# Attention keys transposed on TensorE instead of by DMA, with maxima, phase-change loads and the last tile reordered, in an 8-core post-norm layer

**Trace summary.** The page is one execution under the profiler, slowest core; times in us unless marked ns, Lnnn a source line. Parts: engine busy times, 40 slices in busy tenths (PEclk is TensorE's granted clock), DMA queues, the critical chain, the costliest instruction groups (busy, mean ns, idle before and its releaser), DMA issues.

```text
span 2229.1 us, 31266 instructions; the slowest of 8 cores (2198.1 to 2229.1 us)
## 1 busy us (share of the span) xinstructions
PE 2058.3 (92%) x9520; PEld 903.4 (41%) x9520; DVE 854.3 (38%) x1304; ACT 756.7 (34%) x1238; POOL 540.1 (24%) x738
## 2 busy tenths in 40 slices
PE   4688888888999999997979999999999999999997
PEld 1233333333444444432434444444444444444443
DVE  1356655654666666664530202222022220222202
ACT  2335433446666566663203030310303103031130
POOL 3122212222222222222263005023050230502300
PEclk8899988988999999998999999999999999999999
DMA  9835436455344445447660724607245171451613
GB/s 155 138 96 155 120 91 157 144 163 146 98 134 139 134 142 144 139 147 204 182 210 20 181 84 114 169 24 183 78 119 164 29 185 71 123 161 29 179 30 122
DMA packets 222626, 284.39 MB, mean 128 GB/s; under 512 B 148097, under 2 KB 164610, under 8 KB 219378
## 3 DMA queue, kind: packets, MB, share of 16 engines
q1 hardware_dynamic: 218594, 261.18, 41.6%
q0 software_dynamic: 3872, 21.20, 5.9%
HBM read 215.44 MB, written 54.53 MB: 121 GB/s over the span
## 4 chain that ended last, share of the span: by engine, by line
PE 76%; DMA 8%; issue 5%; ACT 4%; DVE 3%; SPq 2%; POOL 2%; DVEq 0%; ACTq 0%; POOLq 0%
PE r L677 20%; PE r L632 9%; PE r L483 9%; PE r L535 7%; PE o L655 7%; PE r L655 7%; PE r L560 6%; DMA mem<-mem 6%; PE pt L655 3%; PE psc L655 3%; PE r L602 2%; PE o L581 1%; DMA wo_s<-mem 1%; SPq L257 1%; DVE cols L900 1%
## 5 line engine op out<-in xcount | busy, mean ns | idle before, releaser
L773 ACT ACTIVATE mem<-r,cols 128x512 bf16<-128x512 f32 x256 | 198.8, 777 | 798.4 <-PE r L677 798.4
L677 PE MATMUL r<-mem,wts 128*128 128x512 bf16 x2048 | 443.5, 379 | 0.6 <-ACT mem L773 0.6
L677 PEld LDWEIGHTS r<-mem,wts 128*128 128x128 bf16 x2048 | 200.3, 98 | 242.4 <-issue 1.0
L535 PE MATMUL r<-wts,mem 128*128 128x512 bf16 x1024 | 263.2, 403 | 1.1 <-ACT mem L725 1.1
L560 PE MATMUL r<-wts,mem 128*128 128x512 bf16 x1024 | 250.1, 388 | 14.3 <-ACT mem L734 14.3
L483 PE MATMUL r<-mem,wts 128*128 128x512 bf16 x1024 | 239.1, 388 | 5.5 <-DVE mem L800 3.5
L429 POOL TENSOR_SCALAR lnc<-lnc 128x1 f32<-128x1 f32 x64 | 33.9, 530 | 852.1 <-DVE lnc L912 852.1
L632 PE MATMUL r<-wts,mem 128*128 128x512 bf16 x1024 | 224.4, 381 | 11.1 <-DVE mem L931 11.1
L655 PE MATMUL o<-mem 128*128 128x512 bf16 x704 | 209.9, 379 | 0.8 <-DVE mem L949 0.8
L655 PE MATMUL r<-mem 128*128 128x512 bf16 x704 | 209.8, 379 | 0.8 <-DVE mem L949 0.8
L882 DVE SCALAR_TENSOR_TENSOR mem<-mem,cols,r 128x512 bf16<-128x512 bf16 x240 | 168.4, 743 | 100.3 <-PE r L602 100.2
(11 more groups left out here) (79 smaller groups left out, 2140.4 us busy)
## 6 DMA issues: line engine op xcount, KB each, us to landing
mem<-wpj_s SPq DMA_DIRECT2D x128, 512.0 KB, 3.9
mem<-WfcT SPq DMA_DIRECT2D x64, 512.0 KB, 4.3
mem<-WpjT SPq DMA_DIRECT2D x64, 512.0 KB, 4.3
og_s<-mem SPq DMA_DIRECT2D x128, 128.0 KB, 3.7
mem<-xin SPq DMA_DIRECT2D x32, 512.0 KB, 6.1
y<-mem SPq DMA_DIRECT2D x32, 512.0 KB, 4.3
mem<-Wo SPq DMA_DIRECT2D x16, 512.0 KB, 5.5
wfc_s<-mem SPq DMA_DIRECT2D x32, 256.0 KB, 2.6
```

What stands on the lines that cost most here:

```text
L535: mm = e.matmul(out=R[0][:], lhsT=x0[:, k * 512 + c * 128:k * 512 + (c + 1) * 128], rhs=wv[:, h * 4096 + k * 512:h * 4096 + (k + 1) * 512] ...
L677: mm = e.matmul(out=R[o % 2][:], lhsT=wfc[:, o * 1024 + k * 128:o * 1024 + (k + 1) * 128], rhs=x1T[:, k * 512:(k + 1) * 512], start=(k == ...
L773: e.activation(out=h1[:, o * 512:(o + 1) * 512], in_=R[o % 2][:], func=AF.Gelu, scale=col(C_SF), bias=col(C_BFC + o)).then_inc(s["ac_h"], 1)
```

**Starting point.**

- time, median of 3: 2227.43 us (2224.25 to 2235.09)
- the profiled execution's own time: 2230.6 us
- its span on the slowest core: 2229.1 us (cores 2198.1 to 2229.1)
- PE (TensorE matmul) busy: 2058.3 us, 92%
- DVE (VectorE) busy: 854.3 us, 38%
- ACT (ScalarE) busy: 756.7 us, 34%
- POOL (GpSimd) busy: 540.1 us, 24%
- mean granted TensorE clock, slowest core: 0.967

**Reference program.**

```python
# attention, per head, chunk by chunk (S is the state)
gk = log_sigmoid(h @ Wgk1 @ Wgk2 + bgk2) / 16;  b = cumsum(gk) in the chunk
q_g, k_intra, k_state = q*exp(b)*scale, k*exp(-b), k*exp(b_last - b)
o = tril(q_g @ k_intra.T) @ v + q_g @ S
S = S * exp(b_last) + k_state.T @ v
attn = (o * rsqrt(mean(o*o) + eps) * g_norm_w * silu(h @ Wg)) @ Wo
x = layernorm(x + attn)
# feed-forward
def fake_quant_weight(w):
    scale = max(abs(w)) / 127
    return clip(round(w / scale), -128, 127) * scale
def qat_lora_linear(x, W, b, A, B):
    return x @ fake_quant_weight(W).T + b + 2 * (x @ A.T) @ B.T
h = gelu(qat_lora_linear(x, W_fc, b_fc, A_fc, B_fc))
x = layernorm(x + qat_lora_linear(h, W_proj, b_proj, A_proj, B_proj))
```

**Change tried.**

- Keys: two TensorE transposes per step write `ks` of a chunk to PSUM, right after the scores, and VectorE copies the result to `kt`. The transposing DMA, its wait and the third buffers of `ks` and `kt` go.
- Maxima: the 64 pieces for maxima and the 21 for copies are dealt out by a new plan, at most two maxima in a step and one in a step with q and k or right behind one. They stand before `k_out` in VectorE's order, and the two halves of `q_out` stand around the output product.
- Phase change: `Wo` comes in eight parts over steps 118 to 125, and loads of `og` and `x` are spread over steps 115 to 126 and interleaved behind them.
- Last tile: the second half of its `proj` takes one token block at a time, with the weights loaded whole into `wts`, and the second layer norm follows block by block, with the last store in two halves.

```diff
-P_AMP, P_WO, P_BF, P_BP, P_QF, P_QP, P_END = 32, 64, 80, 84, 85, 117, 149
-
...
+N_PC, N_Q = 21, 64
+
+
+def piece_plan():
+
+    kinds, steps = [], {g: [] for g in range(NS + 2)}
+
+    def put(g, kind, n):
+        steps[g].append(len(kinds))
+        kinds.append((kind, n))
+
+    free = [g for g in range(NS) if g not in T1_AT and g != 13][-N_Q:]
+    maxima = [("af", n) for n in range(32)] + [("ap", n) for n in range(32)]
+    copies = [("wo", n) for n in range(16)] + [("bf", n) for n in range(4)] + [("bp", 0)]
+    ready = {}
+    for g in range(10, free[0]):
+        if g in QK_AT:
+            for _ in range(2):
+                if copies and g >= ready.get(copies[0][0], 0) and copies[0][0] != "bf" \
+                        or copies and copies[0][0] == "bf" and g >= ready.get("bf", NS):
+                    if copies[0][0] != "bp" or g >= ready.get("bp", NS):
+                        put(g, *copies.pop(0))
+        for _ in range(1 if g in QK_AT or g - 1 in QK_AT else 2):
+            if maxima:
+                kind, n = maxima.pop(0)
+                put(g, kind, n)
+                if n == 31:
+                    ready["bf" if kind == "af" else "bp"] = g + 3
+    assert not maxima and not copies, (maxima, copies)
+    for n, g in enumerate(free):
+        put(g, "qf" if n < 32 else "qp", n % 32)
+    return kinds, steps
+
+
+KINDS, PIECES = piece_plan()
+STEP_OF = {KINDS[p]: g for g in PIECES for p in PIECES[g]}
+P_END = len(KINDS)
+
+
+def upto(p, kinds):
+
+    return sum(1 for kind, _ in KINDS[:p + 1] if kind in kinds)
 
 
 def quantised(g):
 
-    return next((p for p in PIECES[g] if p >= P_QF), None)
+    return next((p for p in PIECES[g] if KINDS[p][0] in ("qf", "qp")), None)
+
+
+def q_number(p):
+
+    return upto(p, ("qf", "qp")) - 1
 
 
 def qk_before(g):
...
-def stores(p):
-
-    return sum(1 for i in range(p % 2, p + 1, 2) if P_WO <= i < P_BF or i >= P_QF)
+    if KINDS[p][0] in ("af", "ap"):
+        return "ve_am", upto(p, ("af", "ap"))
+    if KINDS[p][0] in ("wo", "bf", "bp"):
+        return "ac_pc", upto(p, ("wo", "bf", "bp"))
+    return "ve_mg", 2 * upto(p, ("qf", "qp"))
+
+
+def out_slot(p):
+
+    n = upto(p, ("wo", "qf", "qp"))
+    return (n - 1) % 2, (n + 1) // 2
 
...
-        ks = [mem[:, 28672 + i * 256:28672 + (i + 1) * 256] for i in range(3)]
-        kt = [mem[:, 35328 + i * 256:35328 + (i + 1) * 256] for i in range(3)]
+        ks = [mem[:, 28672 + i * 256:28672 + (i + 1) * 256] for i in range(2)]
+        kt = [mem[:, 29184 + i * 256:29184 + (i + 1) * 256] for i in range(2)]
...
+        wpl = wts[:, 0:16384]
...
         PB = [R[2], R[3], O[0], O[1], psc, pt]
+        pkt = pt[:, 0:128].bitcast(BF16)
 
...
-                if g < NS:
-                    e.wait_ge(s["gp_ks"], g + 1)
-                    if g >= 3:
-                        e.wait_ge(s["pe_kv"], 2 * g - 4)
-                    e.dma_start_transpose(out=kt[g % 3].rearrange("p (o n) -> p o n", n=128),
-                                          in_=ks[g % 3]).then_inc(s["kd%d" % (g % 3)], 16)
                 for p in PIECES[g]:
                     store_piece(p)
...
-                if g == 119:
-                    e.wait_ge(s["pe_qk"], 128)
-                    for i in range(2):
-                        e.wait_ge(s["qs%d" % i], 16 * stores(P_BF - 2 + i))
-                    e.dma_start(out=wo, in_=wo_s[:, :]).then_inc(s["wo_l"], 16)
-                if g == 114:
+                if 118 <= g < 126:
+                    i = g - 118
+                    if i == 0:
+                        e.wait_ge(s["pe_qk"], 128)
+                        for j in range(2):
+                            e.wait_ge(s["qs%d" % j], 16 * 8)
+                    e.dma_start(out=wo[:, i * 2048:(i + 1) * 2048],
+                                in_=wo_s[:, i * 2048:(i + 1) * 2048]).then_inc(s["wo_l"], 16)
+                if g == 115 or g == 117:
                     e.wait_ge(s["pe_g"], 112)
-                    load_x(1, 0)
-                    load_x(1, 1)
-                if g == 122:
+                    load_x(1, (g - 115) // 2)
+                if g == 122 or g == 126:
                     e.wait_ge(s["pe_o"], 120)
                     e.wait_ge(s["gp_ks"], 120)
-                    load_x(0, 0)
-                    load_x(0, 2)
-                if g == 120:
+                    load_x(0, (g - 122) // 2)
+                if 119 <= g < 127 and g % 2 == 1:
+                    j = (g - 119) // 2
                     e.wait_ge(s["ve_q"], 128)
                     for i in range(4):
                         e.wait_ge(s["so%d" % i], 16 * 4)
-                    for j in range(4):
-                        load_og(0, j)
+                    load_og(0, j)
...
                 e.wait_ge(s["so%d" % i], 16 * 32)
-            for j in range(4):
-                load_og(1, j)
+            load_og(1, 0)
+            load_og(1, 1)
+            e.wait_ge(s["pe_g"], NS)
+            load_x(1, 2)
+            load_og(1, 2)
+            load_x(1, 3)
+            load_og(1, 3)
             sem, val = used(P_END - 1)
             e.wait_ge(s[sem], val)
             e.dma_start(out=bpj, in_=w["bpj"][:, :]).then_inc(s["bpj_l"], 16)
-            e.wait_ge(s["pe_g"], NS)
-            load_x(1, 2)
-            load_x(1, 3)
             for i in range(2):
-                e.wait_ge(s["qs%d" % i], 16 * stores(P_END - 2 + i))
+                e.wait_ge(s["qs%d" % i], 16 * 40)
...
                 load_ring(m)
             for t in range(NT):
-                for m in range(16 * t + 4, min(16 * t + 20, 16 * NT)):
+                for m in range(16 * t + 4, min(16 * t + 20, 16 * NT - 8)):
...
                 for j in range(4):
-                    e.wait_ge(s["ve_y"], 4 * t + j + 1)
-                    e.dma_start(out=yv[:, 4 * t + j, :], in_=xr[t % 2][:, j * 1024:(j + 1) * 1024]
-                                ).then_inc(s["ys_%d%d" % (t % 2, j)], 16)
+                    for dh in range(2 if (t, j) == (NT - 1, 3) else 1):
+                        n = 1024 if (t, j) != (NT - 1, 3) else 512
+                        e.wait_ge(s["ve_y"], 4 * t + j + dh + 1)
+                        e.dma_start(out=yv[:, 4 * t + j, dh * n:(dh + 1) * n],
+                                    in_=xr[t % 2][:, j * 1024 + dh * n:j * 1024 + (dh + 1) * n]
+                                    ).then_inc(s["ys_%d%d" % (t % 2, j)], 16)
+                if t == NT - 2:
+                    e.wait_ge(s["pe_wo"], 8 * NT)
+                    for i in range(4):
+                        e.dma_start(out=wpl[:, i * 4096:(i + 1) * 4096],
+                                    in_=wpj_s[:, 16384 + i * 4096:16384 + (i + 1) * 4096]).then_inc(s["wpl"], 16)
                 if t + 2 < NT:
                     for j in range(4):
                         e.wait_ge(s["ys_%d%d" % (t % 2, j)], 16 * (t // 2 + 1))
                         load_x(t + 2, j)
             for i in range(2):
                 for j in range(4):
-                    e.wait_ge(s["ys_%d%d" % (i, j)], 16 * (NT // 2))
+                    e.wait_ge(s["ys_%d%d" % (i, j)], 16 * (NT // 2 + (i == 1 and j == 3)))
 
         @block.gpsimd
...
                 e.wait_ge(s["ve_q"], 16 * t + 4 * h + 4)
-                if g >= 3:
-                    e.wait_ge(s["kd%d" % (g % 3)], 16 * (g // 3))
+                if g >= 2:
+                    e.wait_ge(s["pe_kt"], g - 1)
                 for oo in range(2):
                     o = 2 * h + oo
                     ce = C_EL + (t % 2) * 32 + o * 4 + c
-                    kk = e.tensor_scalar(out=ks[g % 3][:, oo * 128:(oo + 1) * 128],
+                    kk = e.tensor_scalar(out=ks[g % 2][:, oo * 128:(oo + 1) * 128],
...
                     mm.then_inc(s["pe_sc"], 1)
+                    e.wait_ge(s["gp_ks"], g + 1)
+                    if g >= 1:
+                        e.wait_ge(s["ve_kt"], g)
+                    for d in range(2):
+                        mm = e.transpose(out=pkt[:, d * 128:(d + 1) * 128],
+                                         in_=ks[g % 2][:, d * 128:(d + 1) * 128], identity=ident[:])
+                    mm.then_inc(s["pe_kt"], 1)
                 if u >= 0:
                     tu, cu, hu = tch(u)
...
                              stop=True).then_inc(s["pe_o"], 1)
-                    e.wait_ge(s["kd%d" % (u % 3)], 16 * (u // 3 + 1))
+                    e.wait_ge(s["ve_kt"], u + 1)
                     for d in range(2):
                         if pq is not None:
-                            e.wait_ge(s["ve_mg"], 2 * (pq - P_QF) + d + 1)
...
                             e.wait_ge(s["ve_st"], 2 * u - 1 + d)
-                        e.matmul(out=R[2 + d][:], lhsT=kt[u % 3][:, d * 128:(d + 1) * 128], rhs=vt[u % 3],
+                        e.matmul(out=R[2 + d][:], lhsT=kt[u % 2][:, d * 128:(d + 1) * 128], rhs=vt[u % 3],
...
                     if t == 0 and i == 0:
-                        e.wait_ge(s["wo_l"], 16)
+                        e.wait_ge(s["wo_l"], 16 * 8)
```

(146 more changed lines are left out.)

40 lines of the change are left out of this document (10 added, 30 removed).

**Effect.** The kernel now needs 5.4% less time.

The kernel after takes 2111.94 us (median) against 2231.2 us for the kernel before on the same chip: a ratio of 0.9463, 95% interval 0.9433 to 0.9493, 119.3 us less. The prediction was 2124 us with a range of 2090 to 2165. Now and then an execution of any of these kernels takes longer, with a lower granted clock on the cores of one die (2245.8 us in one of the four behind this median), and comparisons leave it out.

What follows compares the result with a forecast made beforehand. It took TensorE to bound both phases, standing still in between in the first 500 us and at the phase change. Gains summed as 100 - 25 + 20 + 8 = 103 us, giving 2124 us, between 2090 and 2165.

Steps and rivals of the forecast that it cites:

- one loss: Stretches from 57 to 500 us: 80 us of PE idle time plus 30 us lost to the low clock, ended by removing the DMA.
- 25 us against the gain: All 128 steps: 256 transposes on PE cost an estimated 0.2 us a pair, 25 us in sum.
- 100 of the 110 us: Steps from 57 to 500 us: PE runs through and keeps its full clock, regaining 100 of 110 us lost.
- net forecast of 75 us for the steps: Steps: the 100 us regained by PE less 25 us for the pairs of transposes.
- no gain of its own: Steps: the new maxima plan only leaves VectorE, busy 55 to 65%, room for 128 more copies.
- The phase change was set at 20 us: From 1000 to 1160 us, PE idle 28.5 us at clock 0.89: spreading the loads brings 20 us; the 11.1 us layer-norm wait stays.
- The tail was set at 8 us less: End of kernel: of 15 us without matmuls one token block's share, about 7, remains, so 8 us go.
- The strongest way to the other side: Every step: transposes, copy and VectorE's order add a 0.9 us wait, 115 us in all, time 2240 us; slower given 0.03.

**Why the prediction was right, and by how much its terms were off.**

The main cause of the 119.3 us: the state update on TensorE waited 87.5 us in all for a small transposing DMA of the keys. With the keys transposed on TensorE and nothing else changed, this wait was gone and the kernel took 2139.9 us against 2229.1 for the kernel before, measured beside it, 89.1 us less. The wait had two sources. After the first 101 us it was 59.7 us, and there the transfer stood in SyncE's queue behind loads that wait for VectorE or, at the phase change, hold the queue for 22.5 us: with the DMA kept and only issued one step earlier in the same queue, 0.55 us of it was left, while a transfer took as long as before (4.8 us from issue to landing, 4.6 before). Whether its late issue or the loads ahead of it in the DMA engines cost more stays open. In the first 101 us it was 27.8 us, and there the transfers themselves took 19.8 us (median) beside the weight loads: issued a step earlier, they still left a wait of 25.1 us. The prediction named the wait, but neither source.

The other parts bring the rest. On the profiled slowest cores the keys alone shorten the span by 85.5 us, and the whole change by 35.3 us more: 11.0 us up to step 57 by the spread maxima with VectorE's new order, 14.7 us between step 117 and the output projection by the spread loads, 8.9 us in the feed-forward part by the last tile. The first of these is small against the spread of the cores (step 57 comes at 462 to 479 us with the keys alone and at 455 to 467 us with the whole change; the means differ by 8.2 us).

- The prediction read the wait for the transposing DMA, the idle time of PE and the low clock around it as one loss, and expected PE to run through once the DMA was out of the loop. That held: between the q matmuls of steps 2 and 57 PE's idle time fell from 87.1 to 26.9 us and the mean granted clock rose from 0.91 to 0.98, in sum 80.6 us. But it looked only from 57 us on. Before step 2 another 15.6 us went, which no term held: 12.2 us of idle time, 11.9 of it the wait for the keys' first transfers, and 3.5 us of busy time at a granted clock of 1.00 instead of 0.89.
- It set 25 us against the gain for 128 pairs of transposes, 0.2 us a pair, because such short matmuls might not hide their weight loads. The row that it read, a pair of score matmuls of this width in 0.11 us, was the better price: in one step at full clock a pair adds 0.11 us, 14 us in sum, and over 60 steps at full clock it comes to some 0.05 us each. This term was too large by 11 us or more. The Trainium skill's page "TensorE: Matmul & The Clock Gate", part 4 (PE-mode transpose), gives about 390 ns for one 128x128 transpose alone and about 275 ns in one kernel; here the record of one is 219 ns, and back to back it costs 55 ns.
- That 100 of the 110 us would return was too much by 9 us or more: steps 2 to 117 gave 78.3 us net (80.6 less 2.3), to which the transposes' price of 6 to 13 us has to be added. Since price and gain were off by similar amounts, the net forecast of 75 us for the steps came out nearly right by luck.
- It gave the new maxima plan no gain of its own, only room on VectorE for the copies, which it read as busy for 55 to 65%; its rows say 46 to 66%. Room there was: with 128 copies of 0.28 us more no lasting wait arose. But the plan acts: with all parts changed but the keys, step 57 came 42.6 us earlier than before (36.9 us as the mean over the cores). Only 14.2 us of this are a shorter wait for the keys' DMA; the rest are other waits and a granted clock of 0.95 instead of 0.91. Why is not shown: the plan and VectorE's new order weren't tried apart. Once the keys are off the queue, 11.0 us are left. The two gains aren't additive, since the time that the low clock costs can be regained only once.
- The phase change was set at 20 us for spreading the loads, and 18.3 us came. The reason given was incomplete. As means over the cores the stretch took 82.7 us before, 80.9 with the keys moved alone, 77.8 with everything changed but the keys, and 67.8 with the whole change. Before, 16.0 us of it were the wait for the keys' DMA, 10.95 and 5.00 us. With the keys moved alone TensorE waited 9.94 us, by way of VectorE, for the store of a merged weight piece that stood in SyncE's queue behind four transposing loads, and 5.04 us for one that was slow to land; with everything changed but the keys it waited 13.8 us for the keys' DMA.
- The tail was set at 8 us less; the stretch without matmuls at the end went from 15.1 to 6.7 us.
- The strongest way to the other side, a new wait of 0.9 us in every step from the copy behind the transposes, did not come: the steps from 57 to 117 grew by 2.3 us in all. The forecast sum was 103 us and 119 came; the 15.6 us at the start, which no term held, are nearly all of the difference.

**What to carry to other kernels.**

When an engine waits for a small DMA, look at what stands ahead of it in its issuing queue: a wait there for another engine's buffer is passed on to everything behind it, and here moving the small transfer ahead in the queue took away all but 0.55 of 59.7 us of such waiting without making the transfer any shorter. Then look at the DMA engines: where they were full, issuing earlier helped little (27.8 to 25.1 us), and only leaving the DMA did. Split a wait by time before giving it one cause. Two changes that act on the same stretch need not add up, and at a place with two culprits either alone may show little (82.7 to 80.9 or 77.8 us, and 67.8 with both), so test them together as well as apart. A pair of short transposes on a running TensorE should be priced by the distance between neighbours in the trace, and checked on a longer stretch, not by their own records.

**What was not expected of the hardware.**

- Two 128x128 transposes between other matmuls add 0.11 us to the step, though each record lasts 219 ns. With a pair in every step the granted clock from step 57 to 117 was 1.00, as before.
- Four transposing loads of 128x2048 elements in a row hold the issuing queue for 22.5 us (before) and 23.7 us (with the keys alone moved), 12.5 us of the latter in the first; spread out, the first four single ones held it for 4.95, 6.60, 7.78 and 6.02 us.
- The transposing DMA of two 128x128 blocks takes 2.3 us from issue to landing with the DMA engines 12% busy (98 to 123 us), 4.6 us at the median of 57 to 562 us with the engines about half busy, 7.53 us behind three loads of 512 KB, and 19.8 us with the engines busy all the time (37 to 98 us). The Trainium skill's page "VectorE: DVE Perf Modes", section on the three transpose paths, gives 1309 ns for one 128x128 block by this path; here only the idlest stretch comes near it, with 2.3 us for two blocks.
